# Audio tower on eight cores: g1 applied inside the frame splits, three warm-up products, Wo in eight transfers, new instruction orders

**Profile.** How to read it: one execution, slowest core, us unless ns; L and a number is a source line. 1 busy time by engine, 2 the same in 40 slices (tenths; PEclk the granted TensorE clock), 3 DMA queues, 4 the chain that set the end, 5 groups by cost and what they waited for, 6 DMA issues and landing times.

```text
span 91.4 us, 2033 instructions; the slowest of 8 cores (88.5 to 91.4 us)
## 1 busy us (share of the span) xinstructions
PE 81.1 (89%) x708; PEld 60.1 (66%) x708; DVE 68.9 (75%) x163; ACT 49.7 (54%) x80; POOL 30.0 (33%) x60
## 2 busy tenths in 40 slices
PE   5317999998999997999996899999998999899980
PEld 2016548875667864995994699557573787578970
DVE  0016999899899999998895998788988755946330
ACT  0503846898508238965059993959693833832000
POOL 6700253250873542043350304502079702100000
PEclk9999999999999999999999999999999999999999
DMA  2799899970989739259999915859239000002041
GB/s 25 193 228 212 241 325 318 278 243 12 278 262 366 247 50 320 89 104 247 229 308 274 316 56 162 309 98 329 71 110 371 4 0 0 0 0 79 29 172 57
DMA packets 13718, 16.03 MB, mean 175 GB/s; under 512 B 1079, under 2 KB 11431, under 8 KB 13708
## 3 DMA queue, kind: packets, MB, share of 16 engines
q1 hardware_dynamic: 13416, 15.87, 59.2%
q10 hardware_dynamic: 292, 0.03, 0.3%
HBM read 14.96 MB, written 0.75 MB: 172 GB/s over the span
## 4 chain that ended last, share of the span: by engine, by line
PE 53%; DVE 21%; ACT 9%; DMA 8%; issue 4%; POOL 1%; ACTq 0%; DVEq 0%; POOLq 0%
DMA qkv_bias<-in_qkv_bias 8%; PE s_bank L368 5%; PE s_bank L370 5%; PE s_bank L369 5%; PE wide L370 5%; PE wide L369 5%; PE wide L368 5%; DVE stats L1070 4%; PE unit_bank L595 4%; DVE wqkv_lo L1128 4%; PE wide L388 4%; PE s_bank L525 3%; ACT norm L704 2%; DVE h L1206 2%; PE wide L541 2%
## 5 line engine op out<-in xcount | busy, mean ns | idle before, releaser
L368 PE MATMUL s_bank<-weights,acts 128*128 128x512 f32 (+1 forms) x24 | 11.0, 458 | 0.2 <-DVE weights L1128 0.2
L370 PE MATMUL s_bank<-weights,acts 128*128 128x512 f32 (+1 forms) x24 | 9.7, 404 | 0.0
L369 PE MATMUL s_bank<-weights,acts 128*128 128x512 f32 (+1 forms) x24 | 9.7, 403 | 0.0
L368 PE MATMUL wide<-weights,acts 128*128 128x512 f32 (+2 forms) x24 | 8.6, 360 | 0.0
L370 PE MATMUL wide<-weights,acts 128*128 128x512 f32 (+2 forms) x24 | 8.6, 357 | 0.0
L369 PE MATMUL wide<-weights,acts 128*128 128x512 f32 (+2 forms) x24 | 8.5, 356 | 0.0
L949 POOL TENSOR_TENSOR q_stage<-row_stage,with_sin 128x256 f32<-128x256 f32 (+1 forms) x6 | 4.4, 736 | 11.4 <-DVE with_sin L1254 11.4
L369 PE MATMUL wide<-wqkv_lo,hT_hi 128*128 128x384 f32 (+1 forms) x24 | 8.1, 337 | 0.0
L370 PE MATMUL wide<-wqkv_hi,hT_lo 128*128 128x384 f32 (+1 forms) x24 | 8.1, 337 | 0.0
L368 PE MATMUL wide<-wqkv_hi,hT_hi 128*128 128x384 f32 (+1 forms) x24 | 8.1, 336 | 0.0
L1070 DVE BATCH_NORM_STATS2 stats<-row_stage 128x6 f32<-128x512 f32 (+1 forms) x6 | 3.8, 678 | 4.2 <-DMA row_stage<-in_x_rows 4.2
(11 more groups left out here) (180 smaller groups left out, 217.3 us busy)
## 6 DMA issues: line engine op xcount, KB each, us to landing
unit_stage<-in_ffn_units SPq DMA_DIRECT2D x2, 1024.0 KB, 9.4
q_stage<-in_ffn_units SPq DMA_DIRECT2D x2, 1024.0 KB, 8.2
row_stage<-in_ffn_units SPq DMA_DIRECT2D x2, 1024.0 KB, 5.9
w_stage<-in_ffn_units SPq DMA_DIRECT2D x2, 1024.0 KB, 7.7
w_stage<-in_W SPq DMA_DIRECT2D x3, 512.0 KB, 11.4
w_stage<-in_Wqkv SPq DMA_DIRECT2D x3, 512.0 KB, 5.2
row_stage<-in_x_rows SPq DMA_DIRECT2D x2, 512.0 KB, 8.3
w_stage<-in_Wo SPq DMA_DIRECT2D x4, 256.0 KB, 5.9
```

The source lines that it names most:

```text
L368: nc.tensor.matmul(bank, lh, rh, start=first, stop=False)
L369: nc.tensor.matmul(bank, lh, rl, start=False, stop=False)
L370: return nc.tensor.matmul(bank, ll, rh, start=False, stop=last)
```

**Starting point.**

| what | value |
|---|---|
| median of three runs | 93.87 us |
| the profiled execution: time | 93.32 us |
| its span on the slowest core | 91.4 us |
| TensorE busy | 81.1 us (89%), 708 instructions |
| VectorE busy | 68.9 us (75%), 163 instructions |
| ScalarE busy | 49.7 us (54%), 80 instructions |
| GpSimd busy | 30.0 us (33%), 60 instructions |
| HBM read, written | 14.96 MB, 0.75 MB |

**Reference program.**

```python
# x (128, 375, 64) -> 23 tokens per sequence, each 16 frames x 64 = 1024 values
x = x[:, :368, :].reshape(128, 23, 1024)
x = layer_norm(x, g1, b1, 1e-6)              # (x - mean) * rsqrt(var + eps) * g1 + b1
h = layer_norm(x @ W + b, g2, b2, 1e-6)      # W 1024 x 512
h = h + attention(norm(h))                   # 16 heads, 4 groups, head 32, rope, causal mask, Wo
h = h + ffn(norm(h))
# ffn weight: sum over 4 bits of (sigmoid(pweight) - sigmoid(nweight)) * exps * mask * scale
```

**Patch.** The staging tile `x_staged` and `x_scale` go. `x_high` is now four activations for each half tile, one for each block of 128 features, straight from PSUM with g1 as the activation's scale; `x_low` is four fused multiply-and-subtract instructions straight from PSUM. `x_product` waits for its own block. `WARM_UPS` goes from 1 to 3. Wo comes in two halves of four transfers. The calls on every engine and the transfers on the sync queue are reordered.

```diff
-WARM_UPS = 1
+WARM_UPS = 3
...
             def load_wo():
                 sp.wait_ge(wqkv_lo_s, WQKV_PIECES)
-                for g in range(GROUPS):
-                    sp.dma_start(wo_raw[quadrant(g)], Wo[g * P:(g + 1) * P].rearrange("(e d) n -> d e n", d=HEAD)).then_inc(wo_here[g], 16)
+                for i in range(2):
+                    for g in range(GROUPS):
+                        rows = Wo[g * P + i * P // 2:g * P + (i + 1) * P // 2].rearrange("(e d) n -> d e n", d=HEAD)
+                        sp.dma_start(half_of(wo_raw, i)[quadrant(g)], rows).then_inc(wo_here[i], 16)
...
             def x_high(j, i):
-                act.wait_ge(x_scaled, 2 * j + i + 1)
-                nc.scalar.activation(x_half(x_hi, j, i), scaled_half(j, i), ACT.Copy).then_inc(x_hi_s, 1)
+                act.wait_ge(columns_here, 16)
+                act.wait_ge(x_turned, 2 * j + i + 1)
+                for k in range(i * HALF, (i + 1) * HALF):
+                    src, at = turned_block(j, k)
+                    mm = nc.scalar.activation(x_hi[:, k, at], src, ACT.Copy, scale=extra[:, k, 0:1])
+                mm.then_inc(x_hi_s, 1)
...
-            def x_scale(j, i):
-
-                m = TILES[j][1]
-                dve.wait_ge(columns_here, 16)
-                dve.wait_ge(x_turned, 2 * j + i + 1)
-                if 2 * j + i >= 2:
-                    dve.wait_ge(x_hi_s, 2 * j + i - 1)
-                    dve.wait_ge(x_lo_s, 2 * j + i - 1)
-                src = x_bank[j][i].rearrange("p (k t) -> p k t", k=HALF)[:, :, 0:m]
-                g1 = extra[:, i * HALF:(i + 1) * HALF, 0:1].broadcast_to([P, HALF, m])
-                nc.vector.tensor_tensor(scaled_half(j, i), src, g1, ALU.mult).then_inc(x_scaled, 1)
-
             def x_low(j, i):
+
                 dve.wait_ge(x_hi_s, 2 * j + i + 1)
-                split_low(x_half(x_lo, j, i), scaled_half(j, i), x_half(x_hi, j, i)).then_inc(x_lo_s, 1)
+                for k in range(i * HALF, (i + 1) * HALF):
+                    src, at = turned_block(j, k)
+                    nc.vector.scalar_tensor_tensor(out=x_lo[:, k, at], in0=src, scalar=extra[:, k, 0:1],
+                                                   in1=x_hi[:, k, at].bitcast(F32), op0=ALU.mult, op1=ALU.subtract).then_inc(x_lo_s, 1)
```

```diff
             load_rows(0)
             load_w(0)
             load_w(1)
+            load_w(2)
             load_b()
             load_rows(1)
-            load_w(2)
-            load_tables()
+            load_w(3)
             load_rows(2)
-            load_w(3)
             load_w(4)
...
             warm_up()
             x_turn(0, 0)
             x_turn(0, 1)
-            turn_qkv_bias()
             spread_row(0)
             spread_row(1)
             x_product(0, 0)
             x_turn(1, 0)
             x_turn(1, 1)
             x_product(0, 1)
-            fold_turn(0)
             x_product(0, 2)
+            x_product(0, 3)
+            x_product(1, 0)
+            turn_qkv_bias()
             x_turn(2, 0)
             x_turn(2, 1)
-            x_product(0, 3)
-            x_product(1, 0)
...
             own_blocks()
             statistics("x", 0)
-            bias_low()
-            ones_for_bias()
             aggregate("x", 0)
-            x_scale(0, 0)
+            extra_low()
             fold_columns(0)
-            x_scale(0, 1)
-            extra_low()
+            group_rows()
+            fold_place(0)
             w_low(0)
             x_low(0, 0)
             x_low(0, 1)
```

More of the change, by code:

```diff
@@ L164, in audio_tower @@
         probT = sb("probT", [P, 2, HEADS, Q])
-        x_staged = probT[:].rearrange("p i a q -> p i (a q)")
         row_max, row_sum, row_inv = sb("row_max", [P, 2, HEADS]), sb("row_sum", [P, 2, HEADS]), sb("row_inv", [P, 2, HEADS])
@@ L186, in audio_tower @@
         b_here = [sem(f"b_here{i}") for i in range(3)]
-        wo_here = [sem(f"wo_here{g}") for g in range(GROUPS)]
+        wo_here = [sem(f"wo_here{i}") for i in range(2)]
         (columns_here, gates_here, rows_here, bo_here, qkv_bias_here, tables_here, out_stored) = map(sem, (
             "columns_here", "gates_here", "rows_here", "bo_here", "qkv_bias_here", "tables_here", "out_stored"))
-        x_turned, x_scaled, x_hi_s, x_lo_s = map(sem, ("x_turned", "x_scaled", "x_hi_s", "x_lo_s"))
+        x_turned, x_hi_s, x_lo_s = map(sem, ("x_turned", "x_hi_s", "x_lo_s"))
         extra_hi_s, extra_lo_s, w_hi_s, y_acc = map(sem, ("extra_hi_s", "extra_lo_s", "w_hi_s", "y_acc"))
@@ L254, in chunk_heads, with turned_block @@
             return wide[:, :, c * CTOK:(c + 1) * CTOK].rearrange("p s (e q) -> p s e q", q=SEQ)
[L256 to L260, removed]
+        def turned_block(j, k):
+            t, m = TILES[j]
+            return x_bank[j][k // HALF][:, k % HALF * P:k % HALF * P + m], slice(t, t + m)
         out_tokens = out.rearrange("b t d -> (b t) d")
@@ L332, in _ @@
             load_w(1)
+            load_w(2)
             load_b()
             load_rows(1)
-            load_w(2)
-            load_tables()
+            load_w(3)
             load_rows(2)
-            load_w(3)
             load_w(4)
             load_gates()
+            load_tables()
             load_wqkv(0)
+            load_unit(0)
+            load_unit(1)
             load_wqkv(1)
             load_wqkv(2)
-            load_unit(0)
-            load_unit(1)
             load_unit(2)
+            load_unit(3)
             load_wo()
-            load_unit(3)
+            slot_values(0)
             load_unit(4)
             load_output_bias()
-            slot_values(0)
+            load_unit(5)
             slot_values(1)
-            load_unit(5)
+            slot_values(2)
             load_unit(6)
-            slot_values(2)
             slot_values(3)
@@ L403, in x_turn @@
                 if (j, i) == (1, 0):
-                    pe.wait_ge(x_scaled, 1)
+                    pe.wait_ge(x_lo_s, HALF)
                 elif (j, i) == (2, 1):
-                    pe.wait_ge(x_scaled, 3)
+                    pe.wait_ge(x_lo_s, KX + HALF)
                 for k in range(HALF):
@@ L418, in x_product @@
                     pe.wait_ge(rows_out, 1)
-                elif j == 1:
-                    pe.wait_ge(x_scaled, 2)
-                pe.wait_ge(x_lo_s, 2 * j + k // HALF + 1)
+                pe.wait_ge(x_lo_s, KX * j + k + 1)
                 w_split(pe, k)
@@ L465, in project @@
                     pe.wait_ge(bias_on_set, 1)
-                    pe.wait_ge(x_scaled, 2 * NT - 1)
+                    pe.wait_ge(x_lo_s, NT * KX - HALF)
                 elif j == 1:
@@ L588, in unit_product @@
                 if u == 0:
-                    pe.wait_ge(x_scaled, 2 * NT)
+                    pe.wait_ge(x_lo_s, NT * KX)
                 elif u >= 2:
@@ L614, in _ @@
             x_product(0, 1)
-            fold_turn(0)
             x_product(0, 2)
+            x_product(0, 3)
+            x_product(1, 0)
+            turn_qkv_bias()
             x_turn(2, 0)
             x_turn(2, 1)
-            x_product(0, 3)
-            x_product(1, 0)
-            x_product(1, 1)
             x_product(0, 4)
+            fold_turn(0)
             x_product(0, 5)
@@ L625, in _ @@
             x_product(0, 7)
+            turn_angles()
+            x_product(1, 1)
             x_product(1, 2)
             x_product(1, 3)
-            x_product(2, 0)
[L629 to L634, removed]
+            x_product(1, 4)
+            y_fold(0)
+            fold_turn(1)
+            x_product(1, 5)
+            x_product(1, 6)
+            x_product(2, 0)
+            x_product(2, 1)
             x_product(1, 7)
+            y_fold(1)
             turn_f_bias()
-            y_fold(1)
-            x_product(2, 1)
             x_product(2, 2)
@@ L642, in _ @@
             x_product(2, 5)
+            unit_product(0)
+            unit_product(1)
+            h_turn(0)
+            fold_turn(2)
             x_product(2, 6)
-            fold_turn(2)
-            h_turn(0)
             x_product(2, 7)
@@ L648, in _ @@
             project(0, 0)
+            h_turn(1)
             project(0, 1)
-            h_turn(1)
-            unit_product(0)
-            unit_product(1)
             project(1, 0)
@@ L672, in _ @@
             unit_product(4)
-            unit_product(5)
             wo_tile(0)
             values(2)
-            unit_product(6)
+            unit_product(5)
             values(3)
@@ L680, in _ @@
             f_turn(0)
+            unit_product(6)
             unit_product(7)
@@ L810, in wo_high @@
             def wo_high(i):
-                for g in range(GROUPS):
-                    act.wait_ge(wo_here[g], 16)
+                act.wait_ge(wo_here[i], 16 * GROUPS)
                 act.wait_ge(y_acc, NT)
@@ L839, in _ @@
             load_columns()
+            load_row_vectors()
             load_qkv_bias()
-            load_row_vectors()
-            bias_high()
             extra_high()
+            x_high(0, 0)
```

(127 more changed lines are left out.)

**After the run.** The edit cost 4.8% of the run time.

The changed kernel took 98.47 us (median of four runs, 97.44 to 99.94) where the kernel before took 94.8 us beside it. The ratio is 1.0475, 95% interval 1.0305 to 1.0644: slower by 4.75%. The profiled execution took 98.7 us, with a span of 96.8 us on the slowest core; the cores lie between 90.0 and 96.8 us (88.5 to 91.4 before). Runs in which one die was slower at a lower clock are left out of the ratios as long as enough others remain, so 1.0475 is not 98.47 over 94.8; the medians are over all runs.

A forecast was written before the change was run, and what follows sets the result against it. TensorE was taken to bound the kernel from 13 us on, with VectorE close behind. The sum was 93.87 - 2.2 (earlier start) - 0.3 (new orders and Wo halves) = 91.4 us, range 89.8 to 93.2.

The forecast's parts named there:

- The relief of VectorE: Chain behind the turns: scaling gone, 0.68 us for each of six halves, about 4 us; finer splits give back about 1.2.
- The lead: Start of TensorE's stream: first product near 10.3 us, second near 13, so 2 to 2.7 us earlier without gaps.
- the way to the other side: Late weights or frames, a new mid-stream wait, or slow warm-ups: near 93.9 us, 94.5 with a wait; slower by over 2%: 0.06.
- The start: TensorE's idle time, slow spreads and late first product before the stream; counted as 2.2 us in the sum.
- Wo in halves: Transfers of Wo in two halves; counted together with the new orders as 0.3 us more gain.

**Why the prediction was wrong.**

The forecast was 91.4 us, 2 to 3% faster; measured were 98.47 us, slower by 4.75%.

**The main cause.** The sync queue's transfers from Wo on (Wo, the last five of the eight 1 MB units, and the small copies of the values) became late for TensorE, for two reasons. The queue's new tail puts a 1 MB unit ahead of Wo and small value copies ahead of the large units. And the last low split of the projection weights, behind which the queue holds Wo back, was moved back in VectorE's order, so that Wo was issued at 39.8 us instead of 36.8 on the median core (38.3 with the split moved up again; the rest is VectorE being late as a whole). Either keeps the loss. The new tail alone made the kernel before take 101.74 us instead of 93.99. With the old tail and Wo in whole transfers but the late split, the changed kernel took 98.36 us; with that split moved up as well, 95.01 us; with the split alone moved up, 98.69 us. So 3.5 us of the loss go away only when both are put right. (Wo was in whole transfers there as well; both put right with Wo in eight was not run.) What TensorE waits for is seen in the traces: with the new tail for keys or for queries behind Wo and for value copies, and with the old tail and the late split for value copies, whose last one landed 0.09 us before the third group of value products began, on all eight cores.

**How a late transfer became five microseconds.** On the slowest core the changed kernel led by 1.55 us at the last projection. VectorE runs in order; both low splits of Wo stood ahead of the masked keys, where only one did before, so TensorE stood still for 3.14 us, and the granted clock fell to 0.50, its lower level. (This order of VectorE was not put back by itself; with Wo ahead of unit 3 again the wait for the keys was gone and the kernel still took 98.41 us.) The work up to the first value product took 6.55 us instead of 3.92: 2.6 us more from the clock. The Trainium skill says the same of the clock, in "TensorE: Matmul & The Clock Gate", section "What's actually happening": throttled is the default state, and activity releases it. The trace agrees: 1.00 before the stop, 0.50 after it, 1.00 again from about 65 us.

**The step that failed.** "The relief of VectorE should let this lead through the middle, and the end is unchanged." The lead is the 2 to 2.7 us to be won at the start. I summed TensorE's and VectorE's time and took the transfers behind 30 us as given. In the trace before, the DMA engines were busy in the whole stretch from 42 to 51 us (the last column but one, 1.00):

```profile
42.00:51.00 9.00, 8.14 (x93) 6.70 (x85) 7.37 (x23) 4.39 (x9) 2.34 (x4) 1.00 1.00 268
```

The last low split of the projection weights was the gate of the queue; its move was in the diff and I did not price it. In place of the lead, the late transfers made 3.5 us of loss. I had named a late transfer in the middle as the way to the other side, but gave it 94.5 us: one wait, without the waits behind it and without the clock.

**The relief was mis-sized.** I took about 4 us off VectorE and gave 1.2 us back. The four fused pieces of a half take 1.05 to 1.12 us together, starting about 1.0 us before what follows, where the scaling and the subtraction together took about 1.2 us: 0.2 us for each half, 1.2 us in all, and not 2.8. ScalarE's four pieces take 1.1 to 1.2 us for a half where one instruction took 0.6, and its busy time rose from 49.7 to 53.0 us. VectorE's rose from 68.9 to 69.9 us. By the first low split of the projection weights VectorE had no lead at all: it starts at 25.14 us before and 25.18 us after on core 7.

**The start came as early as forecast and was worth nothing.** The sum counts 2.2 us for it. The first product came 2.3 us earlier than before, at 9.74 us (forecast 10.3), and the second at 11.34 (forecast near 13). On core 7 it was not the warm-ups that brought it forward. With three the spreads took 1.90 us instead of 3.62, but with one warm-up in the changed kernel they took 3.65 us on the same core and the first product began at 9.68 us. With three, TensorE was still at the warm-ups until the turns at 6.28 us, although VectorE was reading the frames from 5.13 us on, and it then waited 0.67 us for VectorE. From there to 21 us it waited 3.9 us in all for splits of W and of the frames, 0.2 us before. The arithmetic and the three warm-ups alone, with every order kept, took 96.25 us instead of 93.99: the early lead turned into stops, and all eight cores then had a stretch at the low clock (a mean of 0.83 or less from 14 to 24 us, 1.00 before). With one warm-up instead of three the changed kernel took 97.11 us, with an interval that overlaps, so the warm-ups are not the cause either.

**Wo in halves was right to count as little.** In eight transfers alone the kernel took 94.58 us, ratio 1.0025.

**What stays open.** With the transfers put right, 2.15% (1.3 to 3.0%) of loss is left. The early stops that the arithmetic and the warm-ups bring alone (3.7%) are a candidate. In the profiled execution with both put right seven cores took 89.0 to 91.5 us (88.5 to 91.4 before), and only core 1, which waited 2.99 us for the frames of the second tile and then had a clock of 0.50 from 14 to 16 us, took 93.0. No run took the early stops out.

**What to carry to other kernels.**

When a diff moves a call, ask whom its semaphore gates. Here one low split of 1.2 us, moved behind five short instructions, opened a queue later that still had 6 MB to carry, and that cost 3.35 us once everything else of the queue was as before, and nothing that could be measured while the queue's new tail stood (98.69 against 98.47 us). Time won early is worth something only if the stream of transfers behind it moves as well; and on an engine whose clock can fall behind a stop of its own, price a new wait at more than its length: on the slowest core 3.1 us of waiting cost 5.8 us.

**What the runs showed of the hardware.**

**VectorE stood behind GpSimd.** A subtraction of 128x512 with both inputs in SBUF took 1.65 us instead of 0.68, and one of 128x6 took 1.22 us instead of 0.17, while GpSimd was at its own subtraction; they end 0.55 and 0.02 us behind it. VectorE and then GpSimd, changed kernel, core 7:

```profile
12.07 1.65 DVE L1130 TENSOR_TENSOR weights<-w_stage,weights 128x512 fp32r<-128x512 f32 x1
...
15.08 1.22 DVE L1147 TENSOR_TENSOR norm<-qkv_bias,norm 128x6 f32<-128x6 f32 x1
```

```profile
11.90 1.27 POOL L941 TENSOR_TENSOR weights<-w_stage,weights 128x512 fp32r<-128x512 f32 x1 [1.35 <-ACT weights L719]
15.01 1.27 POOL L941 TENSOR_TENSOR weights<-w_stage,weights 128x512 fp32r<-128x512 f32 x1 [1.83 <-ACT weights L719]
```

The Trainium skill has this in "SBUF — State Buffer", section "SBUF: two separate sides": the port pair that VectorE and GpSimd share is locked for a whole instruction, and a VectorE operation with two SBUF inputs asks for it against a GpSimd one that reads SBUF. The trace agrees: GpSimd began first and took 1.27 us (a mean of 1.29 before), VectorE's took about 1 us longer each time. In the new orders this cost about 2 us of VectorE's tightest stretch on core 7.

**A pause inside a group that waits for nothing is TensorE's instructions coming late.** On 29 cores over all the kernels' traces TensorE paused inside one group of 32 score matmuls, the 3.89 us with Wo ahead of unit 3 being the longest (TensorE went on at 64.28 us). Each time a 16 KB transfer, of the kind that the profile calls instruction, had ended 1.1 to 1.6 us before TensorE went on (at 62.82 us in that case); on the cores without a pause there it had ended at least 1.5 us before. The kernel before has such pauses too, up to 1.42 us. That TensorE reads its instructions by this transfer is my reading of these times, and why the transfer comes late in some runs was not tested.

**Small copies are slow to issue.** Nine value copies of at most 11.5 KB took 7.9 us to issue before and ten took 10.97 us after, where the issue of a 1 MB transfer took 0.4 to 0.6 us before. Whether the units in flight make them slow was not tested.

**Not every stop lowered the clock.** In the changed kernel, after stops of 1.44 and 2.30 us ahead of the last value products cores 2 and 5 kept a clock of 1.00; after stops of 2.26 and 3.27 us cores 1 and 4 had a mean of 0.64 and 0.63 between 72 and 76 us, and after one of 1.89 us ahead of the scores core 3 had 0.58 between 57 and 61 us. So the length of the stop alone does not decide it.
